# Cross-attention block: Wo's low parts, key normalisation and the mask product in another order

**Profile.** The page is one execution under the profiler, slowest core; times in us unless marked ns, Lnnn a source line. Parts: engine busy times, 40 slices in busy tenths (PEclk is TensorE's granted clock), DMA queues, the critical chain, the costliest instruction groups (busy, mean ns, idle before and its releaser), DMA issues.

```text
span 49.7 us, 1097 instructions; the slowest of 8 cores (49.0 to 49.7 us)
## 1 busy us (share of the span) xinstructions
PE 43.5 (87%) x409; PEld 36.5 (73%) x409; DVE 31.2 (63%) x87; ACT 25.2 (51%) x66; POOL 9.6 (19%) x26
## 2 busy tenths in 40 slices
PE   2999807999999999999999999999999999996500
PEld 2999707778875999999397693647889989874400
DVE  0003947569945759305898896979788775747510
ACT  0542355899016950030049699599999772240000
POOL 3300370000283464666000002020202000000000
PEclk9999999999999999999999999999999999999995
DMA  0599989999999999600000000000000000000042
GB/s 0 78 199 307 259 275 262 303 202 335 349 321 312 325 290 323 211 28 0 0 0 0 13 13 0 0 0 0 0 0 0 0 0 13 0 0 0 0 120 65
DMA packets 3381, 5.72 MB, mean 115 GB/s; under 512 B 489, under 2 KB 841, under 8 KB 3376
## 3 DMA queue, kind: packets, MB, share of 16 engines
q1 hardware_dynamic: 3102, 5.54, 38.3%
q10 hardware_dynamic: 274, 0.12, 1.0%
HBM read 5.43 MB, written 0.23 MB: 114 GB/s over the span
## 4 chain that ended last, share of the span: by engine, by line
PE 55%; DVE 17%; ACT 8%; DMA 8%; issue 3%; POOL 3%; DVEq 1%; ACTq 0%; POOLq 0%
PE banks L315 10%; PE banks L197 10%; PE banks L199 8%; PE banks L198 8%; DMA z<-ctx_in 8%; PE banks L256 7%; PE banks L297 7%; DVE stats L512 4%; ACT z L417 3%; PE banks L217 3%; DVE wv_lo L545 3%; ACT ot_hi L464 2%; DVE wo_lo L549 2%; DVE ot_lo L584 2%; POOL rstd L654 2%
## 5 line engine op out<-in xcount | busy, mean ns | idle before, releaser
L449 ACT ACTIVATE probs<-probs,nbias 112x375 f32<-112x375 f32 x16 | 9.5, 598 | 4.2 <-DVE nbias L563 4.2
L563 DVE CUSTOM_DVE_ANT_0 probs<-banks,mask_bias 112x375 f32<-112x375 f32 x16 | 7.8, 546 | 1.1 <-PE banks L297 1.1
L357 PE MATMUL banks<-zeros 128*128 128x128 bf16 x76 | 6.1, 252 | 0.9 <-POOL zeros L678 0.9
L357 PEld LDWEIGHTS banks<-zeros 128*128 128x128 bf16 x76 | 5.7, 115 | 1.1 <-POOL zeros L678 0.9
L197 PE MATMUL banks<-zt_hi,wk_hi 128*128 128x376 f32 x16 | 5.8, 362 | 0.0
L199 PE MATMUL banks<-zt_hi,wk_lo 128*128 128x376 f32 x16 | 5.4, 335 | 0.0
L198 PE MATMUL banks<-zt_lo,wk_hi 128*128 128x376 f32 x16 | 5.3, 333 | 0.0
L315 PE MATMUL banks<-ident,probs 112*128 112x112 f32 (+1 forms) x48 | 5.1, 261 | 0.0
L315 PEld LDWEIGHTS banks<-ident,probs 112*128 112x128 f32 (+1 forms) x48 | 4.7, 140 | 0.4
L512 DVE BATCH_NORM_STATS2 stats<-z 128x6 f32<-128x512 f32 (+1 forms) x3 | 2.1, 686 | 4.5 <-DMA z<-ctx_in 4.5
L554 DVE TENSOR_SCALAR k_sb<-banks 128x375 f32<-128x375 f32 x4 | 2.4, 612 | 2.9 <-PE banks L199 2.8
(11 more groups left out here) (64 smaller groups left out, 81.2 us busy)
## 6 DMA issues: line engine op xcount, KB each, us to landing
wv<-wvT SPq DMA_DIRECT2D x4, 256.0 KB, 5.7
wk<-wkT SPq DMA_DIRECT2D x4, 256.0 KB, 9.0
wq<-wqT SPq DMA_DIRECT2D x4, 256.0 KB, 7.6
wo<-woT SPq DMA_DIRECT2D x2, 512.0 KB, 10.4
z<-ctx_in SPq DMA_DIRECT2D x2, 256.0 KB, 3.8
z<-ctx_in SPq DMA_DIRECT2D x1, 224.0 KB
xt<-xT SPq DMA_DIRECT2D x1, 224.0 KB, 7.3
rows<-x SPq DMA_DIRECT2D x1, 224.0 KB, 10.6
```

The source lines that it names most:

```text
L357: nc.tensor.matmul(banks[:, WARM_BANK, 0:WARM_COLS], zeros[:, 0:128], zeros[:, :], start=True, stop=True)
L449: nc.scalar.activation(probs[:, h, 0:S], probs[:, h, 0:S], ACT.Exp, bias=nbias[:, h:h + 1], scale=-1.0, accum_out=probs[:, h, S:SE]).then_ ...
L563: nc.vector.tensor_tensor_reduce(probs[:, h, 0:S], banks[0:T, S_BANKS[h], 0:S], mask_bias[:, :], -SCALE, -SCALE * LEAST_MAX, ALU.add, ALU. ...
```

**Old kernel.**

- time, median of 3 (us): 51.68 (51.37 to 51.98)
- profiled execution: its own time, span of its slowest core (us): 51.52, 49.7
- spans of the eight cores (us): 49.0 to 49.7
- mean granted TensorE clock of the cores: 0.985 to 1.0
- TensorE, VectorE, ScalarE, GpSimd busy (us): 43.5, 31.2, 25.2, 9.6
- chain that ended last: PE, DVE, ACT, DMA: 55%, 17%, 8%, 8%
- maxima, L563: x16, busy, idle just before them (us): 7.8, 1.1 (waits for scores)
- k_sb with beta, L554: x4, busy, idle before (us): 2.4, 2.9 (waits for K)

**Reference program.**

```python
# x (8, 112, 512), ctx (8, 375, 512), mask (8, 375); W* (512, 512), all float32; 16 heads of 32
a = layer_norm(ctx, eps=1e-5) * ln_gamma + ln_beta
Q = heads(x @ Wq.T); K = heads(a @ Wk.T); V = heads(a @ Wv.T)
scores = einsum('bhtd,bhsd->bhts', Q, K) * 32 ** -0.5
scores = where(mask[:, None, None, :], scores, -inf)
out = merge(softmax(scores) @ V) @ Wo.T
return x + tanh(gate) * out
```

**Modification.** Chunk 0 of the keys is normalised by VectorE instead of ScalarE, ahead of chunk 1, whose normalisation is cut in two column halves, each with a signal of its own; the shift that GpSimd computed for chunk 0 goes. Of the dummy matmuls, six go from the start and the six between the two transposes go. The mask product and its copy move: from ahead of the early V to behind Q's block 0, now ahead of the transposes of chunk 2, in bank 2 instead of bank 3; the copy on ScalarE goes from between the Z and Wv high parts to behind V's copies. The low parts of Wo's blocks 1 to 3 move on VectorE from the end of the kernel to between the groups of maxima. The four scalings of the outputs by the inverse sums run ahead of the low parts by one, and the output product's eight parts, which alternated between the halves, run as 00 01 02 10 03 11 12 13 (half, block).

```diff
--- before.py
+++ after.py
@@ -17,7 +17,7 @@
 EPS = 1e-5
 MASKED = 2.0 ** 127 * 1.5
 LEAST_MAX = -(2.0 ** 126)
-WARM_UP = 64
+WARM_UP = 58
 FILL = 6
 WARM_COLS = 128
 DMA = 16
@@ -67,7 +67,7 @@
         minus_half = sb("minus_half", [128, 1])
         rstd = sb("rstd", [128, C])
 
-        shift = sb("shift", [128, C])
+        shift = sb("shift", [128, 1])
 
         zt_hi, zt_lo = sb("zt_hi", [128, KB, SE], F32R), sb("zt_lo", [128, KB, SE], F32R)
 
@@ -95,7 +95,7 @@
 
         banks = stack.enter_context(nc.psum_tensor("banks", [128, 8, 512], F32))
         WARM_BANK = 2
-        MASK_BANK = 3
+        MASK_BANK = 2
         Q_BANK = 3
         Z_BANKS = (4, 5, 6, 7)
         K_BANKS = (4, 5, 6, 4)
@@ -205,13 +205,14 @@
 
             def transpose_z(c):
                 if c == 0:
+                    pe.wait_ge(z_dve, 1)
+                elif c == C - 1:
                     pe.wait_ge(z_act, 1)
-                elif c == 1:
-                    pe.wait_ge(z_dve, 1)
-                else:
-                    pe.wait_ge(z_act, 2)
                 for k in range(KB):
-                    if c == C - 1:
+                    if c == 1:
+
+                        pe.wait_ge(z_dve, 2 + k // (KB // 2))
+                    elif c == C - 1:
 
                         pe.wait_ge(zl_ready[k], 1)
                     mm = nc.tensor.transpose(banks[:, Z_BANKS[k], 128 * c:128 * c + KEYS[c]],
@@ -248,8 +249,6 @@
             def project_q(k):
 
                 if k == 0:
-
-                    pe.wait_ge(mask_ready, 1)
                     pe.wait_ge(xt_loaded, DMA)
                 pe.wait_ge(wq_loaded[k], DMA)
                 for q in range(Q):
@@ -287,6 +286,7 @@
                     if h == 0:
                         pe.wait_ge(q_ready, 1)
 
+                        pe.wait_ge(mask_ready, 1)
                         pe.wait_ge(v_ready, C - 1)
                         pe.wait_ge(zl_ready[KB - 1], 2)
                     if earlier:
@@ -360,14 +360,13 @@
             keep_busy(WARM_UP)
             pe.wait_ge(ident_ready, 1)
             transpose_z(0)
-            keep_busy(FILL)
             transpose_z(1)
-            spread_mask()
             keep_busy(FILL)
             for k in range(KB):
                 project_early_v(k)
+            project_q(0)
+            spread_mask()
             transpose_z(2)
-            project_q(0)
             project_q(1)
             project_k(0, 0)
             project_k(1, 0)
@@ -397,8 +396,11 @@
             transpose_inverses()
             for q in range(Q):
                 times_v(q)
-            for q in range(Q):
+            for q in range(Q - 1):
                 project_out(0, q)
+            project_out(1, 0)
+            project_out(0, Q - 1)
+            for q in range(1, Q):
                 project_out(1, q)
 
         @block.scalar
@@ -413,8 +415,8 @@
 
             def normalise_z(c):
                 rows_c = slice(0, KEYS[c])
-                act.wait_ge(shift_ready, 1 if c == 0 else 2)
-                nc.scalar.activation(z[rows_c, c, :], z[rows_c, c, :], ACT.Identity, bias=shift[rows_c, c:c + 1],
+                act.wait_ge(shift_ready, 1)
+                nc.scalar.activation(z[rows_c, c, :], z[rows_c, c, :], ACT.Identity, bias=shift[rows_c, 0:1],
                                      scale=rstd[rows_c, c:c + 1]).then_inc(z_act, 1)
 
             def gate():
@@ -473,12 +475,10 @@
             gate()
             high_beta()
             mask_bias_row()
-            normalise_z(0)
             high_wv(0)
             high_z(0, False)
             high_z(1, False)
             high_wv(1)
-            copy_mask()
             high_z(2, False)
             high_wv(2)
             high_z(3, False)
@@ -488,6 +488,7 @@
                 high_z(k, True)
             copy_v(0)
             copy_v(1)
+            copy_mask()
             copy_q()
             for h in range(HEADS - 2):
                 exp(h)
@@ -519,11 +520,11 @@
                 dve.wait_ge(mv_ready, c + 1)
                 nc.vector.tensor_scalar(var_eps[0:KEYS[c], c:c + 1], mv[0:KEYS[c], c, 1:2], EPS, None, ALU.add).then_inc(var_ready, 1)
 
-            def normalise_z(c):
+            def normalise_z(c, cols):
                 rows_c = slice(0, KEYS[c])
                 dve.wait_ge(rstd_ready, c + 1)
-                nc.vector.tensor_scalar(z[rows_c, c, :], z[rows_c, c, :], mv[rows_c, c, 0:1], rstd[rows_c, c:c + 1], ALU.subtract,
-                                        ALU.mult).then_inc(z_dve, 1)
+                nc.vector.tensor_scalar(z[rows_c, c, cols], z[rows_c, c, cols], mv[rows_c, c, 0:1], rstd[rows_c, c:c + 1],
+                                        ALU.subtract, ALU.mult).then_inc(z_dve, 1)
 
             def low_beta():
                 dve.wait_ge(bh_ready, 1)
@@ -596,7 +597,9 @@
                 key_moments(c)
                 variance(c)
             low_beta()
-            normalise_z(1)
+            normalise_z(0, slice(0, D))
+            normalise_z(1, slice(0, HALF))
+            normalise_z(1, slice(HALF, D))
             low_wv(0)
             low_z(0, False)
             low_wv(1)
@@ -618,12 +621,15 @@
             low_wo(0)
             add_beta_k(1)
             maxima(0)
+            low_wo(1)
             add_beta_k(2)
             maxima(1)
             inverses(0)
+            low_wo(2)
             add_beta_k(3)
             maxima(2)
             inverses(1)
+            low_wo(3)
             maxima(3)
             inverses(2)
             copy_pt(0, 1)
@@ -633,17 +639,14 @@
             copy_pt(2, 0)
             copy_pt(2, 2)
             copy_pt(3, 1)
-            low_wo(1)
             scale_o(0)
+            scale_o(1)
             low_o(0)
-            scale_o(1)
+            scale_o(2)
             low_o(1)
-            low_wo(2)
-            scale_o(2)
+            scale_o(3)
             low_o(2)
-            scale_o(3)
             low_o(3)
-            low_wo(3)
             residual(0)
             residual(1)
 
@@ -658,7 +661,7 @@
                 rows_c = slice(0, KEYS[c])
                 pool.wait_ge(mv_ready, c + 1)
                 pool.wait_ge(rstd_ready, c + 1)
-                nc.gpsimd.tensor_scalar(shift[rows_c, c:c + 1], mv[rows_c, c, 0:1], rstd[rows_c, c:c + 1], -1.0, ALU.mult,
+                nc.gpsimd.tensor_scalar(shift[rows_c, 0:1], mv[rows_c, c, 0:1], rstd[rows_c, c:c + 1], -1.0, ALU.mult,
                                         ALU.mult).then_inc(shift_ready, 1)
 
             def high_wk(k):
@@ -685,7 +688,6 @@
             pool.wait_ge(half_ready, 1)
 
             inverse_deviation(0)
-            shift_keys(0)
             inverse_deviation(1)
             inverse_deviation(2)
             shift_keys(2)
```

**Outcome.** Faster: a run takes 2.8% less time than it did.

| | before | after |
|---|---|---|
| median (us) | 51.71 (7 later runs: 51.76) | 50.22 (50.08 to 50.48) |
| ratio to before, 95% interval | | 0.972 [0.965, 0.979] |
| span of the profiled execution, slowest core (us) | 49.7 | 48.3 |
| chain that ended last: PE, DVE, ACT | 55%, 17%, 8% | 77%, 6%, none |

What follows compares the result with a forecast made beforehand. The prediction followed TensorE's path, held up at the end by VectorE's last Wo difference: 0.8 (front) - 0.15 (middle) + 1.3 (end) = 1.95 us, so 51.68 becomes 49.7 us, range 49.2 to 50.7.

Steps and rivals of the forecast that it cites:

- Output product: At the kernel's end: TensorE needs 8 parts of about 0.36 us, ending at 45.5 instead of 46.5; 1.0 us saved.
- Staggering: At the end: with halves staggered, one of two residuals runs under the second half's products; 0.4 us, 0.3 counted.
- Cost between the maxima: In the middle: VectorE's three added differences make maxima 0.3 to 0.5 us later relative to TensorE; 0.15 us charged.
- V's start: In front: earlier normalisation of chunk 0 and one filler group fewer move early V products from 9.70 to near 9.0.
- The wait for the last chunk: Before K: Q's block 0 and mask product fill TensorE's 0.52 us wait, less 0.2 to 0.3 us of mask product.
- 0.8 for the front: All front changes together: K about 0.8 us earlier, if Wq's block 0 has landed by 14.6.
- The feared case: VectorE full between the maxima passes 1.9 us to the end, front gains nothing: 52.3 us; chance of slower 0.03.

**Why the prediction was right in direction and range, and wrong in four of its terms.**

The main cause of the gain is at the end of the kernel. TensorE's output product no longer waits behind VectorE's differences of Wo. With those three differences alone moved between the maxima, the stretch from first output product to the issue of the last store fell from 4.77 to 3.78 us, which is 0.99 of the 1.55 us that the stages give for the whole change (the medians give 1.5). The rest is 0.44 us in front and 0.12 us from the staggered output parts and the reordered scalings together.

- **Output product, forecast 1.0 us less: right in size, and in the cause but for one detail.** The argument was that TensorE needed 8 parts of 0.36 us and lost the rest to VectorE's last difference. With the differences moved, TensorE ran without a gap, and 0.99 us went. But the last difference, block 3's, held TensorE for about 0.66 us only. The other 0.3 us was a wait for the low part of output block 2, which VectorE had made late because block 2's difference of Wo (42.76 to 43.45) stood ahead of it. The kernel before, VectorE's low output and TensorE's first product behind each of the two waits:

```profile
43.99 0.28 DVE L584 TENSOR_TENSOR ot_lo<-ot,ot_hi 128x112 fp32r<-128x112 f32 x1 [0.36 <-ACT ot_hi L464]
44.41 0.34 PE L197 MATMUL banks<-wo_hi,ot_hi 128*112 128x256 f32 x1
...
45.75 0.37 PE L197 MATMUL banks<-wo_hi,ot_hi 128*112 128x256 f32 x1 [0.41 <-DVE wo_lo L549]
```

- **Staggering, forecast 0.3 us: wrong, 0.12 us together with the scalings.** The sum took most of one of the two residuals (0.88 us together) as exposed. But in the old order half 0 is complete one part of 0.36 us ahead of half 1, so the first residual, begun at 46.50 and 0.48 us long, already ran for most of its length under TensorE's last part. Staggering can gain only the rest, 0.12 us. The two were not measured apart; TensorE's 24 products took the same 2.82 us from first start to last start with the old order and the new, so nothing shows a gain from the scalings.
- **Cost between the maxima, forecast 0.15 us: zero.** From the first K product to the first output product both kernels take 24.83 us on the slowest core. VectorE's wait ahead of the maxima went from 1.1 to 0.3 us there. The first of the last four maxima came 15.76 us after the first K product instead of 15.64, so 0.12 us later and not 0.3 to 0.5, and nothing behind it moved.
- **V's start, forecast 0.7 us earlier (9.70 to 9.0): right in size by luck, wrong in its cause.** Counted from the arrival of the first key chunk, which differs from core to core (VectorE's first statistics mark it), V starts 0.68 us earlier. The forecast took it from faster normalisation of chunk 0 (0.3 us), with chunk 1 unchanged, and from one group of dummy matmuls at 0.50 us. With chunk 0 back on ScalarE (and chunk 1 in one piece), V is only 0.11 us later. The remaining 0.57 us comes from two things that no longer stand between the transposes and V: the six dummy matmuls (0.33 us from their first to the next transpose, not 0.50) and the mask product (0.29 us), which the forecast left out here; together they cover it. VectorE does normalise chunk 0 0.47 us earlier, but meanwhile GpSimd's deviation of chunk 1 takes 0.86 us instead of 0.55, so chunk 1 is ready 3.81 us after the first key chunk instead of 3.35 (8.50 - 4.69 against 7.86 - 4.51).
- **The wait for the last chunk, forecast 0.52 us gone less 0.2 to 0.3 for the mask product: wrong by half a microsecond.** From V's first product to K's first it is not 0.25 us less but 0.24 us more (8.10 to 8.34). The 0.52 us was the idle time on the row of TensorE's weight loads. The matmul row of the kernel before shows next to none:

```profile
14.91 0.64 PE L226 MATMUL banks<-wv_hi,zt_lo 128*128 128x512 f32 x2
15.63 0.62 PE L217 MATMUL banks<-ident,z 119*128 119x119 f32 x4
16.09 1.95 PE L256 MATMUL banks<-xt,wq 128*128 128x112 f32 x16
17.80 0.42 PE L197 MATMUL banks<-zt_hi,wk_hi 128*128 128x376 f32 x1
```

The transposes started 5.93 us behind V's first product; in the kernel after, whose next products follow V without a wait, V's 24 matmuls take 5.71 us, so TensorE had lost 0.22 us there. Against that stand the mask product (0.29 us) and a cost that the forecast put at nothing: Q's blocks 0 and 1 took 1.71 us side by side (16.09 to 17.80), and 0.97 and 0.90 us now that the mask product and the transposes part them, 0.16 us more.
- **Still, Q's block 0 ahead of the last transposes is worth 0.5 us in the new kernel.** With the transposes moved back ahead of it, K came 13.32 us after the first key chunk instead of 12.83 to 12.88, and the kernel took 50.66 us instead of 50.22. V now starts 0.68 us earlier, but the last chunk's statistics, deviation, shift and normalisation end only 0.45 us earlier (10.62 us after the first key chunk instead of 11.07), so the wait of 0.22 us grew to 0.45 us (6.16 us from V's first product to the transposes instead of 5.71). The reorder fills a wait that the other parts of the change create, not the one that the old profile showed.

The sum was 0.8 - 0.15 + 1.3 = 1.95 us; measured by stages it is 0.44 + 0 + 1.11 = 1.55 us. Its 0.8 for the front is less than its own terms give (0.7 for V and about 0.25 for the wait), so the front came out only 0.36 us under the sum, and the cost of 0.15 us that did not come made up for part of it. The feared case, VectorE full between the maxima, did not come: the kernel with the end alone changed took 50.55 us, a ratio of 0.976 [0.969, 0.983].

**What to carry to other kernels.**

Subtractions that need only weights belong where their engine waits for another, not between the last results and the product that uses them: here three of them, moved, gave two thirds of the gain. Measure a wait of TensorE from start to start, against a run in which the same matmuls go on without one: the row of weight loads showed 0.74 us where 0.45 was lost, the matmul row 0.31. A product put between two groups can cost more than its own time: parting Q's two blocks took 0.16 us beside the 0.29 of the mask product. Price a filler by the wait that stands there after all parts of the change are in, and an overlap at the end by how much already runs under the last product.

**What the runs showed of the hardware.**

VectorE and GpSimd slow each other on small and large operations alike. GpSimd's deviation, a 128x1 power, took 0.86 us beside VectorE's 128x512 normalisation and 0.55 alone. VectorE's third difference of Wk, 128x512, took 1.09 us in the kernel before, begun at 18.65 beside GpSimd's high part of Wk (18.58 to 19.20), and 0.68 to 0.69 us three other times. The copy of the inverse sums, 112x128 on GpSimd, took 0.29 us at 30.05 before the change; it takes 0.66 and 0.67 us beside Wo's differences:

```profile
29.81 0.66 POOL L678 COPY row_inv<-inverse 112x128 f32<-112x128 f32 x1 [6.82 <-DVE inverse L570]
32.87 0.67 POOL L678 COPY row_inv<-inverse 112x128 f32<-112x128 f32 x1 [2.40 <-DVE inverse L570]
```

Nothing waited for these copies. The slowing of the deviation was isolated by holding VectorE back until it had ended (0.55 us on all eight cores, 0.86 on all eight otherwise); that of the copies and of the difference was only read from the traces.

The Trainium skill, page "SBUF — State Buffer", section "Who interferes with whom", says that the two engines share one pair of ports as an exclusive lock, taken by a VectorE tensor_scalar in a two-port mode, or against a reading GpSimd operation by a VectorE operation with two SBUF inputs, and that "the other **fully blocks**". This case's traces agree on which pairs disturb each other (they do not show in which mode the normalisation ran). They show less than full blocking in size, as far as GpSimd's recorded spans can be taken at their word: the deviation began at 6.88, VectorE's operation ended at 7.33, and the deviation grew by 0.31 us, not by the 0.45 us that they overlapped.
